# Root of step t+2 in step t, and scores ahead of the probabilities' transposition in attention

### What is the reference?

```python
q = jnp.einsum('bsd,ed->bse', x, Wq).reshape(bsz, seqlen, HQ, D)   # 32 heads, D = 128
k = jnp.einsum('bsd,ed->bse', x, Wk).reshape(bsz, seqlen, HK, D)   # 8 heads
q = _rope(_rmsnorm(q, q_norm_w), pos)    # rmsnorm: t * rsqrt(mean(t * t) + EPS) * w
k = _rope(_rmsnorm(k, k_norm_w), pos)
k_all = jnp.concatenate([kc, k], axis=1)     # 512 cached keys + 32 new ones
v_all = jnp.concatenate([vc, v], axis=1)
scores = jnp.einsum('bqhd,bkhd->bhqk', q, k_all) * SCALE
probs = jax.nn.softmax(jnp.where(valid[:, None, None, :], scores, -1e+30), axis=-1)
o = jnp.einsum('bhqk,bkhd->bqhd', probs, v_all)
```

### What was edited?

On ScalarE, step t of the rope stage takes the root of t+2 instead of that of t+1 (the first two roots are taken ahead of the loop). On TensorE, attention step i issues the scores of i+2 ahead of the transposition of the probabilities of i; the values of i-1 come last as before.

```diff
@@ ScalarE, rope_block
                     t = n * G + g
-                    if g < G - 1 or not final:
-                        root(t + 1, (g + 1) % 2)
+                    if g < G - 2 or not final:
+                        root(t + 2, g % 2)
@@ ScalarE, ahead of the blocks
             for t in range(2):
                 square(t, t, first=True)
-            root(0, 0)
+                root(t, t)
             square(2, 2)
@@ TensorE, attention
             def attention_step(i):
-                p_transpose(i, i)
-                if i % STEPS == 0 and i:
-                    sums_transpose(1 - i // STEPS % 2)
-                if i == G * STEPS - 1:
-                    pe.wait_ge(inverse_ready, G - 1)
-                    sums_transpose(1)
                 if i + 2 < G * STEPS:
                     b, hk = divmod(i + 2, HK)
                     if hk % (HK // 2) == 0:
                         pe.wait_ge(query_lo_done, b * 2 + (hk // (HK // 2) + 1))
                     pe.wait_ge(key_lo_done, i + 3)
                     pe.wait_ge(masked_max, i + 1)
                     scores(i + 2, b % 2, hk)
+                p_transpose(i, i)
+                if i % STEPS == 0 and i:
+                    sums_transpose(1 - i // STEPS % 2)
+                if i == G * STEPS - 1:
+                    pe.wait_ge(inverse_ready, G - 1)
+                    sums_transpose(1)
                 if i >= 1:
                     values(i - 1)
```

### Where does the old version spend its time?

One profiled execution on the slowest core, in us unless ns is written; L12 is line 12 of the kernel. 1 busy time (PEld: TensorE's weight loads), 2 busy tenths in 40 slices (PEclk: granted clock), 3 DMA queues, 4 the chain that ended last, 5 costly groups with the idle time before them and its releaser, 6 DMA issues.

```text
span 1580.0 us, 33020 instructions
## 1 busy us (share of the span) xinstructions
PE 1498.0 (95%) x9270; PEld 1276.6 (81%) x9271; DVE 1200.1 (76%) x2290; ACT 919.7 (58%) x2629; POOL 575.2 (36%) x519
## 2 busy tenths in 40 slices
PE   6999999996999999989999999999999999899898
PEld 6466666764777777769999999999999998788686
DVE  2667767777599999987888888888888888455663
ACT  2236656651456566557877787877787776232241
POOL 1012222217166666673444444444444441000200
PEclk7999999997999999989999999999999999999899
DMA  6414676337534346545888888898888894577531
GB/s 209 160 59 181 219 250 221 100 100 252 200 97 130 100 136 203 153 126 181 260 285 282 291 282 282 281 291 280 288 277 290 279 340 148 189 261 240 183 118 54
DMA packets 221813, 326.90 MB, mean 207 GB/s; under 512 B 21715, under 2 KB 161619, under 8 KB 217844
## 3 DMA queue, kind: packets, MB, share of 16 engines
q1 hardware_dynamic: 178052, 209.09, 41.6%
q0 software_dynamic: 23968, 84.54, 16.1%
q10 hardware_dynamic: 19664, 31.73, 5.5%
HBM read 266.70 MB, written 58.59 MB: 206 GB/s over the span
## 4 chain that ended last, share of the span: by engine, by line
PE 78%; DVE 7%; DMA 5%; ACT 4%; issue 4%; POOL 1%; ACTq 1%; SPq 1%; DVEq 0%; POOLq 0%
PE ps L1240 13%; PE ps L1226 7%; PE ps L1046 6%; PE ps L1215 4%; PE ps L1213 4%; PE ps L1214 4%; PE ps L1242 3%; PE ps L1154 3%; PE ps L1156 3%; PE ps L1155 3%; PE ps L1282 3%; PE ps L1283 3%; PE ps L1284 3%; PE ps L1070 3%; PE ps L1072 3%
## 5 line engine op out<-in xcount | busy, mean ns | idle before, releaser
L1240 PE MATMUL ps<-stage,cache 128*128 128x128 f32 x2048 | 270.6, 275 | 0.6 <-DVE ot_sb L1770 0.5
L1240 PEld LDWEIGHTS ps<-stage,cache 128*128 128x128 f32 x2048 | 251.6, 192 | 1.1 <-issue 1.0
L624 POOL DMA_INDIRECT cache<-in_v_pages,value_rows x120 | 134.9, 1124 | 231.7 <-PE ps L1242 202.3
L1731 DVE TENSOR_TENSOR key_lo<-cache,key_hi 128x544 fp32r<-128x544 f32 x256 | 201.8, 788 | 3.7 <-ACT key_hi L829 3.7
L870 ACT ACTIVATE p_all<-p_all,negmax 128x544 f32<-128x544 f32 x256 | 187.5, 732 | 0.2 <-DVE negmax L1750 0.2
L1750 DVE CUSTOM_DVE_ANT_0 p_all<-ps,mask_all 128x544 f32<-128x544 f32 x256 | 183.2, 716 | 1.4 <-issue 1.0
L880 ACT ACTIVATE stage<-ps 128x256 f32<-128x256 f32 x256 | 98.2, 384 | 130.5 <-PE ps L1227 123.9
L1213 PE MATMUL ps<-key_hi,query_hi 128*128 128x288 f32 (+1 forms) x512 | 169.3, 331 | 0.0
L829 ACT ACTIVATE key_hi<-cache 128x544 fp32r<-128x544 f32 x256 | 163.9, 640 | 2.9 <-DMA cache<-in_k_pages 2.9
L1226 PE MATMUL ps<-ident,p_all 128*128 128x128 f32 x1024 | 154.9, 274 | 7.3 <-ACT p_all L870 7.1
L1550 DVE TENSOR_TENSOR w_lo<-cache,w_hi 128x1024 fp32r<-128x1024 f32 x94 | 114.6, 1220 | 59.1 <-ACT w_hi L701 59.1
(11 more groups left out here) (243 smaller groups left out, 3597.6 us busy)
## 6 DMA issues: line engine op xcount, KB each, us to landing
cache<-in_k_pages SPq DMA_DIRECT2D x512, 128.0 KB
cache<-in_experts SPq DMA_DIRECT2D x16, 1536.0 KB, 7.3
rope_dram<-stage SPq DMA_DIRECT2D x80, 256.0 KB, 2.5
q_all<-rope_dram SPq DMA_DIRECT2D x32, 512.0 KB, 3.8
arena<-o_dram SPq DMA_DIRECT2D x30, 448.0 KB, 3.9
arena<-inverse_dram SPq DMA_DIRECT2D x30, 448.0 KB, 4.8
routed_dram<-arena ACTq DMA_DIRECT2D x47, 256.0 KB, 2.0
o_dram<-acc ACTq DMA_DIRECT2D x32, 256.0 KB
```

The costliest lines, as they stand in the source:

```text
L1240: mm(bank(6)[:, 0:P], v_sb[slot][:, c, hk * D:(hk + 1) * D], pt_sb[n % 2][:, c * P:(c + 1) * P], start=c == 0, stop=False)
L1731: nc.vector.tensor_tensor(key_lo[:, slot, :, keys], k_sb[slot][:, :, keys], key_hi[n % RING][:, :].rearrange("p (c k) -> p c k", k=PSIZE), ...
```

### What were the times without the change?

| | before |
|---|---|
| median of 3 runs (lowest to highest) | 1579.8 us (1577.57 to 1580.83) |
| time of the profiled execution | 1581.86 us |
| its span | 1580.0 us |
| TensorE busy | 1498.0 us (95%) |
| VectorE busy | 1200.1 us (76%) |
| ScalarE busy | 919.7 us (58%) |
| GpSimd busy | 575.2 us (36%) |

### What happened to the run time?

Run time went up by 3.4%.

The changed kernel takes 1632.6 us (median of 4 runs, 1629.2 to 1636.3) against 1580.2 us: ratio 1.0335, 95% interval 1.031 to 1.0361. It is 52 us slower. The profiled execution took 1629.2 us, its span is 1627.4 us, 47.4 us over the span of before.

The account below looks back on a forecast made before the run. TensorE was taken to bound both stages, held up in the rope stage by VectorE and that by ScalarE; 1579.8 - 17 (rope) - 2 (tail) - 1 (attention start) + 4 (stall) = about 1564 us, range 1554 to 1576 us.

Parts of the forecast that it names:

- The rope stage: Rope stage: the earlier root saves VectorE 0.60 us a wait, two steps fall from 6.94 to 6.40 us, 17 us won.
- a shorter tail: Tail of the rope stage: VectorE is a step further on, about 2 us more won.
- The price of the new attention order: Attention: values of i-1, now right behind the turn, wait for the copy of output i-2; some 32 steps, 4 us lost.
- The start of attention: Start of attention: the scores of 2 fill part of the wait for the first exponential, about 1 us won.
- The way to the other side: Rope pair stays at 6.9 us, output-copy stall in every attention step adds 13 us, ending near 1591 us; slower 0.09.

### Why was the prediction wrong?

The main cause of the measured outcome: in the new order the scores of i+2 are issued ahead of the turn of i, and the low part of the keys that they multiply isn't there yet. VectorE makes it behind its copy of the turned probabilities (the turn is TensorE's transposition of them) of one step before. That closes a loop of turn, copy, low part, scores and next turn that is 2.72 us long, while a step of the kernel before, which TensorE fills, takes 2.42 us. Over 256 steps attention grew from 634.8 to 708.4 us, and the 20 us won in the rope stage could not pay for it: 1632.6 us instead of 1580.2.

- **The rope stage: right.** The prediction was that the earlier root frees VectorE of a wait of 0.60 us in every second step, that TensorE sets the pace again at 6.40 us for two steps instead of 6.94, and that this and a shorter tail give 19 us. The steps came out at 6.40 us, the stage 20.0 us shorter: 17.7 us up to the fourth transposition from its end, for which 17 had been put, and 2.3 us behind it, for which 2 had been put. VectorE's waits for the root fell from 42 to 3. With the earlier root alone the kernel took 1559.0 us, ratio 0.9865 (0.9836 to 0.9893).
- **The price of the new attention order (scores ahead of the turn): the step that failed.** The prediction held that the order "can win only at the start" and that its one cost is the values' wait for the copy of an earlier output, 4 us in all. It looked at what the values need, now that they follow the turn directly, and not at what the moved scores need. The output copy ended the values' wait once, for 0.5 us. The scores waited in 243 of 256 steps, in 181 of them for the low part of the keys by the trace's own naming, and the order cost 73.6 us, not 4. Measured from the start of VectorE's copy, the scores of before began 2.11 us later; in the new order they could begin some 1.3 us sooner than that (the length of a turn and of a set of scores, 0.55 + 0.75 us), which is 0.81 us after the start of the copy. The low part is there only 1.06 us after it, by copy and subtraction when VectorE is not slowed: an estimate of 0.25 us lost in a step, near the 0.29 measured. Everything needed for this stood in the trace of before.
- **The start of attention: missed by a little.** The scores of step 2 were to fill the wait for the first exponential and give 1 us. They waited 1.16 us themselves for the masked maximum of an earlier step, and the first turn came 5.7 us after the first scores instead of 5.0.
- **The way to the other side** that was named, a stall for the output copy in every step and a rope stage still held up, to 1591 us, had the right place (a wait of TensorE on VectorE in every attention step) and the wrong operand, and was too small by a factor of nearly six: 0.05 us a step were put where 0.29 were lost. The rope stage was not held up. Its sum also leaves 2 us unexplained, as 1579.8 + 13 is 1593.

That the loop is the cause was shown by cutting and by lengthening it. With the low part of the keys moved ahead of the copy, and nothing else, the changed kernel fell to 1578.2 us, and attention from 708.4 to 654.7. With one unread copy put into the loop, which delays the low part by 0.20 us, attention took 758.1 us, 49.7 us more for 253 copies (1686.5 us in all, a single run), although VectorE idles 0.8 us in each step. The 20 us that were left with the low part moved belonged to the same scores: one step in eight waited for GpSimd's low part of the queries or for a low part of the keys slowed beside it. With the high part of the keys ahead of that of the queries on ScalarE the stall stayed at 0.44 us and passed to the queries, 1573.5 us; with the queries made one step sooner as well, it went, and the kernel took 1559.1 us, as much as the 1559.0 with the old attention order and the earlier root.

So the new order of TensorE's work shows no cost of its own where its operands are early; whether the old order would gain from the same earlier operands was not measured. There was little to win by a new order: in the old one weight loads already filled 98.6 of 100 us in the middle of attention.

### What carries over to other kernels?

When an instruction moves forward in an in-order queue, list every operand of that instruction, not only of those that now stand next to it, and set its new start against the end of each producer. Then follow each producer back: if it stands behind something that waits for an instruction which the moved one now delays, the step has become a loop, and its length is the sum of its parts, however idle the engines on it are. Ask first what a new order could win: here TensorE's weight loads already filled 98.6% of the time in the middle of the stage, and the order that was to gain 1 us cost 73.6.

### What did the runs show of the hardware that was not expected?

TensorE can lose time and still look busy: steps 12% longer (2.72 against 2.42 us) lowered its matmul busy time from 99.3 to 98.3 us in 100, and the granted clock stayed at 1.00, the upper of its two levels, in both. The spacing of one line and the number of matmul records (862 to 773) showed the loss in full, the weight loads (98.6 to 91.1) in part.

VectorE's subtraction of two SBUF tiles took 0.72 us alone and 1.35 us when a GpSimd subtraction had started 0.49 us before it; it ended 0.57 us after GpSimd's end (903.39 to 903.96), so most of its 0.72 us lay behind the other. In the kernel before the same subtraction began 0.90 us after GpSimd's, took 0.96 us and ended 0.58 us after its end (904.27 to 904.85). The Trainium skill, "SBUF — State Buffer", section "SBUF: two separate sides", says that a VectorE operation with two SBUF inputs and a GpSimd operation that reads SBUF do not divide their common port pair: the one that starts first holds it for its whole instruction, and the other is blocked. The two cases agree, as VectorE ended at the same distance behind GpSimd however much earlier it had begun, and they show the wait as a longer instruction and not as idle time.
